# Projections of the last of four graph layers: own stage in split precision, or tile by tile inside the third gather pass in full float32

## The diff under test

The last layer's weights are loaded into four free pieces of `big` and `stage` at the start of the third pass, as float32 and not split. 59 steps after a tile's end TensorE multiplies the tile's rows by them (four float32 matmuls in the program), 67 steps after it VectorE adds the bias and writes the result over the tile's rows in `acc`, and SyncE stores it. The bias of the second product of layer 2, until now a matmul with one row, is added to x by VectorE 30 steps after the tile's end. The first loads for the scoring stage are issued two tiles before the end, the stage's masks and ScalarE's repeats of them are made earlier or spread over the first eight groups, and waits are put on the stores of single tiles.

```diff
+    Z_AT, Z_OUT = 59, 67
...
-        raw3 = flat_ring[:, KB * D:2 * KB * D].rearrange("p (k d) -> p k d", k=KB)
-        raw3h = flat_ring[:, KB * D:2 * KB * D].rearrange("p (k h j) -> p k h j", k=KB, h=H)
+        w3 = [big[:, 8 * FW:8 * FW + D], big[:, 8 * FW + D:8 * FW + 2 * D], stage[:, 3 * D:4 * D], stage[:, 4 * D:5 * D]]
         raw_wh = big[:, 4 * FW:4 * FW + KB * D].rearrange("p (k h j) -> p k h j", k=KB, h=H)
         aw_bc = big[:, 8 * FW:8 * FW + 2 * D].rearrange("p (s h j) -> p s h j", s=2, h=H)
-        wb_early = stage[:, D:2 * D]
         prod = stage[:, 0:D].rearrange("p (h j) -> p h j", h=H)
-        wb_bc = flat_ring[:, (2 * KB + 2) * D:(2 * KB + 3) * D]
-        b2_row = big[0:1, 10 * FW:10 * FW + D]
+        wb_bc = big[:, 10 * FW:10 * FW + D]
...
+        def stored(engine, t):
+
+            engine.wait_ge(table_st[(3 * TILES + t) % 3], table_value(3 * TILES + t))
...
+            def rows_out(k):
+                V.wait_ge(pj_z, 2 * TILES + k + 1)
+                V.tensor_tensor(acc[0:TN, k, :], bank[6][0:TN, :], wb_bc[0:TN, :], ALU.add).then_inc(pj_out, 1)
+
+            V.wait_ge(b2_in, 16)
+            for i in range(STEPS + Z_OUT):
...
+                k = ended.get(i - 30)
+                if k is not None:
+                    own.mark(V.tensor_tensor(x[0:TN, k, :], x[0:TN, k, :], b2_bc[0:TN, :], ALU.add))
+                if i == STEPS + 32:
+                    V.wait_ge(stepped, 3 * SIGNALS)
+                    V.memset(u_rows, 0.0).then_inc(far_ok, 1)
...
+                k = ended.get(i - Z_OUT)
+                if k is not None:
+                    rows_out(k)
-            for k in range(KB):
-                V.wait_ge(w_hi, 3 * KB + k + 1)
-                V.tensor_tensor(wl[:, k, :], raw3[:, k, :], wh[:, k, :].bitcast(F32), ALU.subtract).then_inc(w_lo, 1)
...
-            V.memset(u_rows, 0.0).then_inc(far_ok, 1)
-            for n in range(TILES + 2):
-                t = n - 2
-                if 0 <= t < TILES:
-                    V.wait_ge(pj_z, 2 * TILES + t + 1)
-                    if t >= 3:
-                        V.wait_ge(table_st[(3 * TILES + t) % 3], table_value(3 * TILES + t - 3))
-                    V.tensor_tensor(zbuf(3 * TILES + t), bank[6 + t % 2][0:TN, :], wb_bc[0:TN], ALU.add).then_inc(pj_out, 1)
-                t = n
-                if t < TILES:
-                    q = t % 2
-                    V.wait_ge(pj_hi, 2 * TILES + t + 1)
-                    V.tensor_tensor(hTl[:, q, :, :].rearrange("p k n -> p (k n)"), acc[:, t, 0:KB * TN],
-                                    hTh[:, q, :, :].rearrange("p k n -> p (k n)").bitcast(F32), ALU.subtract).then_inc(pj_lo, 1)
+            rows_out(TILES - 1)
+
+            def src_hot(k):
+                V.wait_ge(sp_in[k % 2], 48 * (k // 2 + 1))
+                if k >= 3:
+                    V.wait_ge(u_mm, (k - 2) * PAIRS)
+                V.tensor_scalar(out=sp_hot[k % 3][0:SK], in0=sp[k % 2][0:SK], scalar1=digit[0:SK, 0:1], scalar2=None,
+                                op0=ALU.is_equal).then_inc(sp_ok, 1)
+
+            stored(V, 22)
+            src_hot(0)
+            for to, flag, end in ((cont, keep, 0), (cont_back, nlast, CE - 1)):
+                own.mark(V.tensor_scalar(out=to, in0=flag, scalar1=-1.0, scalar2=2.0 * BIG, op0=ALU.add, op1=ALU.mult))
+                V.wait_ge(v_own, own.n)
+                V.memset(to[:, :, end:end + 1], -2.0 * BIG).then_inc(cont_ok, 1)
+            for flag in (pf, pb_):
+                own.mark(V.tensor_scalar(out=flag, in0=flag, scalar1=-1.0, scalar2=BIG, op0=ALU.add, op1=ALU.mult))
...
-            A.wait_ge(g1_z, TILES)
-            A.wait_ge(w3_in, 64)
-            for k in range(KB):
-                A.copy(wh[:, k, :], raw3[:, k, :]).then_inc(w_hi, 1)
-            A.wait_ge(g2_z, TILES)
-            for t in range(TILES):
-                g = 2 * TILES + t
-                A.wait_ge(s_rows, t + 1)
-                if t >= 2:
-                    A.wait_ge(pj_z, g - 1)
-                A.copy(hTh[:, t % 2, :, :].rearrange("p k n -> p (k n)"), acc[:, t, 0:KB * TN]).then_inc(pj_hi, 1)
...
+            def repeat(b, back):
+                A.copy(repeated(b, back).rearrange("p (h e) -> p h e", e=CE),
+                       (cont, cont_back)[back][:, b, None, :].to_broadcast([RS, H // 2, CE])).then_inc(cont_rep, 1)
+
+            stored(A, 20)
             dst_hot(0)
+            stored(A, 21)
             dst_hot(1)
             A.wait_ge(cont_ok, 2)
-            A.wait_ge(pj_z, 3 * TILES)
-            for b in range(RB):
-                for back, flag in enumerate((cont, cont_back)):
-                    A.copy(repeated(b, back).rearrange("p (h e) -> p h e", e=CE),
-                           flag[:, b, None, :].to_broadcast([RS, H // 2, CE])).then_inc(cont_rep, 1)
+            A.wait_ge(g1_z, TILES)
+            for t in range(TILES - 3, TILES):
+                stored(A, t)
...
+                if k < 2 * RB:
+                    repeat(k // 2, k % 2)
...
+                    if rows_made:
+                        P.wait_ge(pj_out, 2 * TILES + rows_made)
                     product(0, bank[6][0:TN, :], g1_z)
+                    first_products += 1
...
-                        P.matmul(bank[7][0:TN, :], yT[:, b, :], raw_w[:, b, :], start=(b == 0), stop=False)
-                    P.matmul(bank[7][0:TN, :], ones[0:1, 0:TN], b2_row, start=False, stop=True).then_inc(g2_z, 1)
+                        last = P.matmul(bank[7][0:TN, :], yT[:, b, :], raw_w[:, b, :], start=(b == 0), stop=(b == KB - 1))
+                    last.then_inc(g2_z, 1)
...
+                k = ended.get(i - Z_AT)
+                if k is not None:
+                    P.wait_ge(w3_in, 64)
+                    P.wait_ge(s_rows, k + 1)
+                    P.wait_ge(y_rows, first_products)
+                    for b in range(KB):
+                        last = P.matmul(bank[6][0:TN, :], rows_T(k)[:, b, :], w3[b], start=(b == 0), stop=(b == KB - 1))
+                    last.then_inc(pj_z, 1)
+                    rows_made += 1
+
+
+            P.wait_ge(x_new, 3 * TILES)
+            P.wait_ge(pj_out, 3 * TILES)
...
+                    S.dma_start(b2_bc[:, :], g2_in.rearrange("(a d) -> a d", a=1).to_broadcast([128, D])).then_inc(b2_in, 16)
...
+            for n in range(3 * TILES - 3, 3 * TILES):
+                S.wait_ge(table_st[n % 3], table_value(n))
+            for b in range(KB):
+                S.dma_start(w3[b].rearrange("p (h j) -> p h j", h=H),
+                            Ws_in[:, b * 128:(b + 1) * 128, :].rearrange("h p j -> p h j")).then_inc(w3_in, 16)
+
+
+            def store_rows3(t):
+                S.wait_ge(pj_out, 2 * TILES + t + 1)
+                S.wait_ge(table_st[t % 3], table_value(3 * TILES + t - 3))
+                store_tile(3 * TILES + t, acc[0:TN, t, :])
+
+            S.wait_ge(src_pl_out, 48)
             for k in range(TILES):
-                if k == TILES - 3:
-                    S.wait_ge(stepped, 3 * SIGNALS)
-                    for b in range(KB):
-                        S.dma_start(raw3h[:, b, :, :], Ws_in[:, b * 128:(b + 1) * 128, :].rearrange("h p j -> p h j")).then_inc(w3_in, 16)
-                if k == TILES - 1:
-                    S.wait_ge(g2_z, TILES)
-                    S.dma_start(wb_bc, Wb_in.rearrange("(a h) j -> a (h j)", a=1).to_broadcast([128, D])).then_inc(wb_in, 16)
+                if k == TILES - 2:
+                    for g in range(2):
+                        load_dst(g)
+                        load_src(g)
                 S.wait_ge(s_out, k + 1)
                 S.dma_start(rows_of(score_table, k)[0], u_all[:, k, :]).then_inc(u_st[k % 2], 16)
+                if k < TILES - 1:
+                    store_rows3(k)
...
-            for t in range(TILES):
-                S.wait_ge(pj_out, 2 * TILES + t + 1)
-                store_tile(3 * TILES + t, zbuf(3 * TILES + t))
...
-            S.wait_ge(pj_lo, 3 * TILES)
-            S.wait_ge(src_pl_out, 48)
-            for k in range(2):
-                load_dst(k)
-            for k in range(2):
-                load_src(k)
+            store_rows3(TILES - 1)
```

More of the change, by code:

```diff
@@ L135, in build @@
         tid = sb("tid", [128, TILES])
-        dstf = sb("dstf", [RS, RB, CE])
+        b2_bc = sb("b2_bc", [128, D])
         masked = sb("masked", [RS, RB, CE])
@@ L174, in build @@
         flat_ring = ring[:, :, :].rearrange("p a b -> p (a b)")
+        dstf = b2_bc[0:RS, :].rearrange("p (b e) -> p b e", b=RB)
         flat_acc = acc[:, :, :].rearrange("p a b -> p (a b)")
@@ L274, in build @@
         zeros = ident[0:1, 1:TN + 1]
-        wide = dstf[0:1, :, :].rearrange("p b e -> p (b e)")
+        wide = b2_bc[0:1, :]
         iota_p = bank[3][:, 0:TN]
@@ L309, in build @@
         b_in_sb = signal("b_in_sb")
+        b2_in = signal("b2_in")
         w3_in = signal("w3_in")
-        wb_in = signal("wb_in")
         ws_in = signal("ws_in")
@@ L828, in later_weights @@
```

(82 more changed lines are left out.)

## The computation

```python
# L2:  agg = segment_sum(h[send], rec);  y = h + agg
#      x = x + relu(y @ W1 + b1) @ W2 + b2
h = maximum(layernorm(x), 0)
# L3, for each of 8 heads (Ws: 512 x 64 each):
Wx = h @ Ws[i] + Wb[i]
s = Wx[dst] @ a_w[i, :64] + Wx[src] @ a_w[i, 64:] + a_b[i]
alpha = segment_softmax(leaky_relu(s, 0.2), dst)
out_i = segment_sum(alpha[:, None] * Wx[src], dst)
x = x + concat(out_i)
```

## Where the time went without the edit

| | us |
|---|---|
| three runs | 2801.47 (2801.34 to 2808.18) |
| profiled execution, its own time | 2796.46 |
| its span | 2795.2 |

### One profiled run, no edit

One profiled execution on the slowest core, in us unless ns is written; L12 is line 12 of the kernel. 1 busy time (PEld: TensorE's weight loads), 2 busy tenths in 40 slices (PEclk: granted clock), 3 DMA queues, 4 the chain that ended last, 5 costly groups with the idle time before them and its releaser, 6 DMA issues.

```text
span 2795.2 us, 33625 instructions
## 1 busy us (share of the span) xinstructions
PE 2355.7 (84%) x9004; PEld 1265.1 (45%) x9004; DVE 1644.1 (59%) x3895; ACT 350.1 (13%) x528; POOL 1693.5 (61%) x1774
## 2 busy tenths in 40 slices
PE   6889999998788888886788888879778598989998
PEld 5634444443222222221454444547777454444454
DVE  7587666664245453332344454444778877777776
ACT  4300000000000000000000000001655300000000
POOL 0277777776577777775777777720000077777776
PEclk9999999999899999997999999989998699999999
DMA  6496767786677777775777777732434177777776
GB/s 164 128 291 204 207 207 208 218 265 199 181 217 230 235 221 237 220 219 171 210 211 210 210 211 211 209 86 82 160 105 131 33 217 221 221 221 222 224 222 193
DMA packets 203686, 547.21 MB, mean 196 GB/s; under 512 B 51006, under 2 KB 52407, under 8 KB 203524
## 3 DMA queue, kind: packets, MB, share of 16 engines
q0 software_dynamic: 141120, 462.16, 55.3%
q1 hardware_dynamic: 61222, 80.57, 9.4%
q10 hardware_dynamic: 1182, 2.33, 0.3%
HBM read 511.73 MB, written 33.19 MB: 195 GB/s over the span
## 4 chain that ended last, share of the span: by engine, by line
PE 56%; DMA 20%; DVE 10%; POOL 7%; issue 6%; ACT 1%; SPq 0%; ACTq 0%; DVEq 0%; POOLq 0%
PE tiles L1335 29%; DMA ring<-table,src_t 18%; POOL ring L1593 7%; PE upper L1298 6%; PE last_bank L1298 3%; PE tiles L1332 3%; PE last_bank L1474 3%; PE tiles L1333 2%; PE upper L1534 2%; PE upper L1287 1%; DVE ring L1110 1%; PE upper L1337 1%; DMA acc<-dst_places 1%; PE iota_bank L1534 1%; PE tiles L1534 1%
## 5 line engine op out<-in xcount | busy, mean ns | idle before, releaser
L1593 POOL DMA_INDIRECT ring<-table,src_t x1760 | 1688.1, 959 | 1013.9 <-PE last_bank L1574 395.4
L1335 PE MATMUL tiles<-ring,sel 128*125 128x512 f32 x2640 | 1389.3, 635 | 189.4 <-DMA ring<-table,src_t 103.4
L1335 PEld LDWEIGHTS tiles<-ring,sel 128*125 128x125 f32 x2640 | 424.0, 190 | 686.0 <-issue 675.9
L434 DVE TENSOR_TENSOR sel<-iota_bank,dl_t 128x500 f32<-128x500 f32 (+1 forms) x330 | 221.9, 674 | 409.4 <-PE tiles L1335 273.8
L1110 DVE TENSOR_TENSOR ring<-ring,last_bank 128x512 f32<-128x512 f32 x440 | 294.6, 684 | 146.1 <-DMA ring<-table,src_t 143.9
L1332 PE MATMUL tiles<-ring,sel 128*125 128x512 f16 x440 | 186.0, 423 | 97.8 <-DMA ring<-table,src_t 85.1
L1337 PEld LDWEIGHTS upper<-big,sel 128*125 128x125 f32 x880 | 168.0, 191 | 218.2 <-issue 218.2
L1333 PE MATMUL tiles<-ring,sel 128*125 128x512 f16 x440 | 176.7, 402 | 0.0
L1332 PEld LDWEIGHTS tiles<-ring,sel 128*125 128x125 f16 x440 | 61.3, 139 | 210.0 <-issue 196.3
L721 DVE TENSOR_SCALAR sel<-node_iota,dl_t,w_t 128x125 f32<-128x125 f32 x440 | 136.3, 355 | 6.7 <-PE tiles L1335 6.4
L1298 PE MATMUL upper<-wh,hTh 128*125 128x512 f32 x252 | 118.1, 469 | 10.7 <-DVE hTl L970 7.2
(11 more groups left out here) (308 smaller groups left out, 2544.7 us busy)
## 6 DMA issues: line engine op xcount, KB each, us to landing
ring<-table,src_t POOLq DMA_INDIRECT x1760, 3.7
table<-stage SPq DMA_DIRECT2D x75, 224.0 KB
acc<-dst_places SPq DMA_DIRECT2D x55, 256.0 KB, 3.5
acc<-src_digits SPq DMA_DIRECT2D x55, 224.0 KB
x<-in_x SPq DMA_DIRECT2D x25, 224.0 KB
table<-acc SPq DMA_DIRECT2D x25, 224.0 KB
out<-x SPq DMA_DIRECT2D x25, 224.0 KB
x<-in_x SPq DMA_DIRECT2D x4, 1120.0 KB
```

What stands on the lines that cost most here:

```text
L434: V.tensor_tensor(to, iota_p[:, None, :].to_broadcast([CE, SB, TN]), dl_t[:, i:i + SB, None].to_broadcast([CE, SB, TN]), ALU.is_equal).the ...
L1335: last = P.matmul(to, sel[:, n % SELS, :], ring[:, r, :], start=False, stop=True, skip_group_check=True)
L1593: G.indirect_dma_start(out=(ring16 if layer == 2 else ring)[:, n % RING, :], out_offset=None, in_=table[layer][:, :], in_offset=bass.Indir ...
```

## A guess before measuring

GpSimd's gathers, one per 1.25 us, were taken to pace the third pass, with nothing overlapping between it and the scores. 81 - 4 - 4 - 10 = 63 us less than 2801.5 gave about 2738 us, range 2722 to 2757.

## Timing with the edit

Change in run time: -3.2%.

The changed kernel takes 2716.65 us (median of 4 runs, 2709.87 to 2718.74), the kernel before 2803.52 us on the same chip (2801.34 to 2808.18). The ratio is 0.968, with a 95% interval of 0.9659 to 0.9702: 87 us less.

The account below looks back on a forecast made before the run.

Parts of the forecast that it names:

- The main cause: Third pass: GpSimd paces it; the projections add 34 us to TensorE per 300 us window, less than its 39.2 us idle.
- The step on the stretch between: Between third pass and scores: 81 us (1881.7 to 1962.7) leave the path; score-table round trip and VectorE's work show 10 us more.
- The step on the tail: Behind the third pass's last gather: two of four remaining products delay the last tile's chain, about 4 us net of bias matmuls.
- The step on TensorE's load: Third pass: the added product, 2.5 us net per tile, brings TensorE to 98% load and fits barely; 4 us for stalls.
- scoring keeps its length: Scoring stage, behind the third pass: its length was forecast unchanged, so it added 0 us to the sum.
- The way to the other side: Third pass: TensorE becomes pacemaker, every tile costs 3.6 us and a repeated gather latency; 90 us more, about 2812; slower 0.03.
- the last pass: The pass behind scoring: its length was forecast unchanged.

## Afterwards

### Why the prediction was right in its direction and wrong in its size

**The main cause, forecast rightly.** The forecast was that 25 projections leave a stretch in which they ran alone, and fit into TensorE's idle time in the third pass, because GpSimd paces that pass at 1.25 us for each gather. This is shown: the time from the last score product to the first product of the scoring stage fell from 88.5 to 10.0 us, 78.5 of the 86.7 us that the span fell, while the pass grew by 1.6 us (549.9 to 551.4), which is within what executions with the same work in the pass differ by (550.0 to 552.8). With the same float32 projections put behind the pass, and the stores and loads with them, the kernel took 2808.5 us, 97 us more than a control, the changed kernel with two register operations more (2711.2), and no better than before the change; its pass, without a projection in it, was no shorter (551.5 us). With the bias matmul put back on TensorE it took 2715.9 us at the control's ratio to the kernel before (0.968 both), so VectorE's addition of the bias did not make the room; about 2 us in the tail may be its gain (40.0 us against 41.9 at nearly the same clock), less than the times can show.

**The step on the stretch between: 81 us less 10 us, measured 78.5.** I took the exposed stretch from 1881.7 us to the last projection (1962.7 us), and then charged the changed kernel with 10 us for the score table's round trip and VectorE's splitting and masks. The start was read 1 us too early: the last score product ends at 1882.8, so the stretch is 79.9 us. The 10 us is what is seen (10.0), in part by luck: VectorE waited in it for the last tile's projection (5.2 us), which I had not put there, and with that projection cut to 16 columns the stretch was 8.8 us. Nor was all of VectorE's splitting hidden before: some 4 us of it (1885.4 to 1889.3) stood ahead of the first projection. And the kernel before had a wait of the same kind behind its projections: 8.6 us until the loads of the scoring stage, issued after the last store, had come in (1962.7 to 1971.3). I named that late load and did not count it. What counts is the exposed time up to the first product of the scores in both kernels (88.5 and 10.0 us), and I had taken it up to there in one of them only.

**The step on the tail (from the issue of the last gather to the end of the last score product): 4 us more, measured 5.2 us less.** This is the largest error, 9 us, and the step failed in its sign. I said that two of the four projections behind the last gather delay the last tile's chain, 4 us net of the bias matmuls, and asked nothing of the clock. The tail is a chain between TensorE and VectorE. At each norm TensorE stood idle for about 4 us before the change (4.1 and 3.8), and its granted clock was 0.76 from 1850 to 1883 us; with projections in those gaps (0.7 and 0.5 us idle) it was 0.96, and matmuls of the chain behind the gaps ran 1.4 to 1.8 times as fast (the last second product 3.68 us for 5.83). With the four projections behind the last gather cut to 16 columns the clock was 0.75 again and the tail 45.6 us against 42.0 in the control, with less work in it. Of five executions without the bias matmul, the two without projections in the tail took 44.5 and 45.6 us, the three with each projection made once 40.0 to 42.0. With the bias matmuls back beside the projections it took 41.9, so the projections alone can make up the difference to the 47.0 us before. The Trainium skill states in "TensorE: Matmul & The Clock Gate", section "Wait — 56ns, not 53.3ns?", that matmuls of 512 columns start 426.7 ns apart at the lower level and 215.7 ns at the upper; this case agrees, with float16 aggregation matmuls at 0.43 us and 0.22 us. I had the 0.71 of 1850 to 1900 us in my own table and did not ask what the new work would do to it.

**The step on TensorE's load: "98%, it fits, but barely", 4 us of stalls, measured 1.6.** The fit was right, the margin too small. With each projection made twice the pass grew by 11.3 us only, and from the 232 gathers in 300 us of that run (240 before), in which TensorE never waited for a gather, its load with one projection is estimated at 88%. Two things make the busy share an upper bound: a matmul at the end of a run is shown with 0.38 us where the next one starts after 0.22 us, and part of the busy time was at the lower clock, which more work gives back. Which of the two weighs more was not measured.

**The step "scoring keeps its length": measured 5.7 us less.** I took the spreading of ScalarE's mask repeats as bookkeeping. With the repeats in one lump again, scoring took 227.3 us against 224.3, and ScalarE's third selection of targets started 3.4 us behind the first product and not 1.8. That is one execution, and the kernel with the bias matmul put back, whose repeats are spread, took 226.5 in its one, so the cause is likely and its 3 us are uncertain. The remaining 2.7 us are argued, not shown.

**The way to the other side**, TensorE as the pacemaker at 2812 us, did not come about. Its price was also added up wrongly: 25 tiles at 3.6 us are the 90 us that I gave, and with the latency of 4 us for each that I named they would be 190. With each projection made twice TensorE did become the pacemaker, and even that cost 20.9 us over the control (2732.1 us), not 90: ring slots that come free late slow the gathers by what TensorE lacks, and do not add a whole latency for each tile.

Together: 63 us were forecast. The tail gives 9.2 us more, the stretch between 7.5, scoring 5.7, the pass 2.4, the last pass 0.4, and the later start of the pass takes back 1.6: 86.7 us, up to rounding.

### What to carry to other kernels

Work that stands in a stretch of its own, where nothing overlaps, is worth moving into a stretch that another engine paces, even in a dearer form: here a projection of 3.43 us in the pass cost nearly nothing, and one of 2.80 us behind it cost its full time. When the gain of such a move is summed, take the exposed time from the last work of one stage to the first work of the next, in both kernels, with the loads that wait for the end. And where a latency chain leaves TensorE idle for microseconds at a time, ask for the granted clock first: here independent matmuls in the gaps made the chain shorter, 42.0 us with them and 45.6 without.

### What the runs showed of the hardware

- Removing about 8 us of matmuls from a tail of 42 us made it 3.6 us longer, because TensorE's granted clock in it (1850 to 1883 us) fell from 0.95 to 0.75. In all, tails without projections took 44.5 and 45.6 us, tails with them (made once, and without the bias matmul) 40.0 to 42.0.
- GpSimd issued its gathers 1.25 us apart in the pass whether TensorE was shown busy for 83% of it (projections behind the pass, clock 0.92 to 1.00), 87% (before) or 92% (after), beside 25 stores more of 250 KB in the last case. With TensorE at 100.00 us of 100 the rate fell only to 78 gathers in place of 80.
